# A second mixture's head in another order, and two mixtures that end by halves of the batches

### Which function is being tuned?

```python
def _L1_ffn_ref(x, Wg, gamma, beta, W1, b1, W2, b2):           # 8 experts, top 2, F = 512
    scores = xf @ Wg
    w, idx = jax.lax.top_k(scores, K)
    ...
    h = jax.nn.relu(jnp.einsum('end,edf->enf', normed, W1) + b1[:, None, :])
    out = jnp.einsum('enf,efd->end', h, W2) + b2[:, None, :] + xf[None, :, :]
    y = jnp.einsum('ne,end->nd', cw, out)

def _L2_ffn_ref(x, norm_g, norm_b, slot_g, slot_b, scale, slot_embeds, Wg, bg, Wu, bu, Wd, bd):
    x = _layernorm(x, norm_g, norm_b)                          # 16 experts, 64 slots, F = 256
    se = _layernorm(slot_embeds, slot_g, slot_b) * scale
    logits = jnp.einsum('bnd,esd->bnes', x, se)
    dispatch = jax.nn.softmax(logits, axis=1)                  # over the tokens
    combine = jax.nn.softmax(logits.reshape(x.shape[0], x.shape[1], -1), axis=-1)
    slots = jnp.einsum('bnd,bnes->besd', x, dispatch)
    gate = jax.nn.gelu(jnp.einsum('besd,edf->besf', slots, Wg) + bg[None, :, None, :], approximate=False)
    up = jnp.einsum('besd,edf->besf', slots, Wu) + bu[None, :, None, :]
    eout = jnp.einsum('besf,efo->beso', gate * up, Wd) + bd[None, :, None, :]
    return jnp.einsum('bns,bso->bno', combine, eout)
...
x = x + _L1_ffn_ref(_layernorm(x), ...)
x = x + _L2_xattn_ref(ctx_1024, _layernorm(x), ctx_1024, ...)  # attention "a2"
x = x + _L2_ffn_ref(_layernorm(x), ...)
x = x + _L3_xattn_ref(_layernorm(x), ctx_1024, ctx_1024, ...)  # attention "a3"
```

### What does the change do?

On ScalarE three chunks of exponentials run before the first copy, and the later ones stand between the copies and the stores of slots. On TensorE four chunks of logits run ahead instead of three. On VectorE the copies and stores stand one place earlier or later. The second layers of m1's last expert, and the products that end m2, run for batches 0 and 1 first and then for 2 and 3; behind each half VectorE adds to x and makes the statistics, GpSimd the power and VectorE the normalized half for the attention that follows (`begin`, `spreads`, `normed`). The attention's own norm is gone. The counts of the semaphores follow and are left out here.

```diff
--- before.py
+++ after.py
...
@@ -482,7 +482,9 @@
             def attention(stage, bias):
                 v = turn(stage)
-                rstd(v, "at")
+                for h in range(2):
+                    pool.wait_ge(sem["at_mv"], v("at_mv", 3 * h + 3))
+                    pool.tensor_tensor(ARS[:, 2 * h:2 * h + 2], AVE[:, 2 * h:2 * h + 2], EXPO[:, 0:2], ALU.pow).then_inc(sem["at_rs"], 1)
                 pool.wait_ge(sem["at_xn"], v("at_xn", NB))
                 pool.tensor_tensor(X[:, :, :], X[:, :, :], BC[:, bias, :].unsqueeze(1).to_broadcast([128, NB, D]),
...
@@ -761,16 +763,22 @@
                     act.activation(SLS[:, 2 * k:2 * k + 2, 0, :], bank(SLOTS[k % 2]).rearrange("p (a n) -> p a n", a=2),
                                    ACT.Identity, bias=vec("norm_b")).then_inc(sem["m2_sh"], 1)
-                exps(0)
-                exps(1)
-                for k in range(8):
-                    if k + 2 < 8:
-                        exps(k + 2)
-                    if k % 2 == 0:
-                        turned_even(k)
-                    if k >= 1:
+                for k in range(3):
+                    exps(k)
+                for k in range(0, 4, 2):
+                    turned_even(k)
+                    if k:
                         slots_high(k - 1)
-                slots_high(7)
+                    exps(k + 3)
+                    slots_high(k)
+                    exps(k + 4)
+                turned_even(4)
+                slots_high(3)
+                exps(7)
+                slots_high(4)
+                turned_even(6)
+                for k in range(5, 8):
+                    slots_high(k)
                 def slots_out(k):
...
@@ -888,6 +896,30 @@
                 src, high_half, low_half = piece(p)
                 dve.scalar_tensor_tensor(low_half, src, WS, high_half, ALU.mult, ALU.subtract).then_inc(by("wl"), 1)
+            def begin(v, done, h):
+
+                for b in (2 * h, 2 * h + 1):
+                    dve.wait_ge(sem[done], b + 1)
+                    last = dve.bn_stats(AST[:, b, :], X[:, b, :])
+                last.then_inc(sem["at_mv"], 1)
+
+            def spreads(v, h):
+
+                dve.wait_ge(sem["at_mv"], v("at_mv", 3 * h + 1))
+                dve.memset(PASS[:, 2:3], 0.0)
+                for b in (2 * h, 2 * h + 1):
+                    last = dve.bn_aggr(AMV[:, b, :], AST[:, b, :])
+                last.then_inc(sem["at_mv"], 1)
+                dve.wait_ge(sem["at_mv"], v("at_mv", 3 * h + 2))
+                dve.tensor_scalar(AVE[:, 2 * h:2 * h + 2], AMV[:, 2 * h:2 * h + 2, 1], LN_EPS, None, ALU.add).then_inc(sem["at_mv"], 1)
+
+            def normed(v, h):
+
+                dve.wait_ge(sem["at_rs"], v("at_rs", h + 1))
+                for b in (2 * h, 2 * h + 1):
+                    dve.tensor_scalar(AN[:, b, :], X[:, b, :], AMV[:, b, 0:1], ARS[:, b:b + 1], ALU.subtract,
+                                      ALU.mult).then_inc(sem["at_xn"], 1)
+
             def a1():
                 v = turn("a1")
                 x = X
...
@@ -1054,19 +1086,13 @@
                                                     x[:, b, :], ALU.mult, ALU.add)
                 last.then_inc(sem["a1_done"], 1)
-            def attention(stage, prev):
+            def attention(stage):
                 v = turn(stage)
                 x = X
                 def after(name, k=1):
                     dve.wait_ge(sem["at_" + name], v("at_" + name, k))
-                if prev:
-                    dve.wait_ge(sem[prev], 1)
-                stats(v, "at", 0, x, begun=prev is None)
-                if stage == "a2":
-                    low_piece(last_pieces()[1])
-                norm(v, "at", 0, x)
                 for h in range(2):
                     after("qh", h + 1)
...
@@ -1221,14 +1247,17 @@
                             last.then_inc(sem["m1_acc"], 1)
                         else:
                             for h in range(2):
-                                after("dn_ps", 4 * e + 4 + h)
+                                after("dn_ps", 4 * e + 1 + h)
                                 for b in (2 * h, 2 * h + 1):
                                     dve.scalar_tensor_tensor(x[:, b, :], bank((0, 3)[h], N * b, N * b + N), GATES[:, b, e:e + 1],
                                                              x[:, b, :], ALU.mult, ALU.add).then_inc(sem["m1_done"], 1)
-                                for b in (2 * h, 2 * h + 1):
-                                    after("done", b + 1)
-                                    last = dve.bn_stats(AST[:, b, :], x[:, b, :])
-                            last.then_inc(sem["at_mv"], 1)
+                                begin(turn("a2"), "m1_done", h)
+                                if h == 0:
+                                    spreads(turn("a2"), 0)
+                            normed(turn("a2"), 0)
+                            spreads(turn("a2"), 1)
+                            low_piece(last_pieces()[1])
+                            normed(turn("a2"), 1)
             def m2():
                 v = turn("m2")
...
@@ -1276,15 +1305,18 @@
                 for k in range(8):
                     largest(k)
                     kept(k)
+                    if k in (4, 6):
+                        turned_odd(k - 3)
+                    if k in (5, 7):
+                        slots_low(k - 5)
                     if k:
                         shares(k - 1)
-                    if k >= 3 and (k - 3) % 2 == 1:
-                        turned_odd(k - 3)
-                    if k >= 4:
-                        slots_low(k - 4)
+                    if k == 6:
+                        slots_low(1)
+                turned_odd(5)
                 shares(7)
+                slots_low(3)
                 larger(1)
-                turned_odd(5)
                 slots_low(4)
                 larger(2)
                 slots_low(5)
...
@@ -1326,15 +1358,17 @@
                         k = e - 7
                         dve.tensor_tensor(CTT[:, k, :, :], bank4(2), CTT[:, k, :, :], ALU.add).then_inc(sem["m2_lm"], 1)
-                after("cm_ps", 8)
                 for h in range(2):
-                    last = dve.reciprocal(NR2[:, 2 * h:2 * h + 2], PS[:, 2 + h, 0:2 * (D + 1)].rearrange("p (b n) -> p b n", b=2)[:, :, D])
-                step(last)
-                for b in range(NB):
-                    at = (D + 1) * (b % 2)
-                    last = dve.scalar_tensor_tensor(x[:, b, :], bank(2 + b // 2, at, at + D), NR2[:, b:b + 1],
-                                                    x[:, b, :], ALU.mult, ALU.add)
-                last.then_inc(sem["m2_done"], 1)
+                    after("cm_ps", h + 1)
+                    dve.reciprocal(NR2[:, 2 * h:2 * h + 2], PS[:, 2 + h, 0:2 * (D + 1)].rearrange("p (b n) -> p b n", b=2)[:, :, D]).then_inc(sem["m2_nr"], 1)
+                    after("nr", h + 1)
+                    for b in (2 * h, 2 * h + 1):
+                        at = (D + 1) * (b % 2)
+                        dve.scalar_tensor_tensor(x[:, b, :], bank(2 + h, at, at + D), NR2[:, b:b + 1],
+                                                 x[:, b, :], ALU.mult, ALU.add).then_inc(sem["m2_done"], 1)
+                    begin(turn("a3"), "m2_done", h)
+                    spreads(turn("a3"), h)
+                    normed(turn("a3"), h)
             def m3():
                 v = turn("m3")
...
@@ -1800,14 +1834,21 @@
                             if c == 0 and e >= 3:
                                 after("acc", e - 2 + (e > 4))
-                            after("ring", 4 * (e - 1) + c + 1)
-                            for h in range(2):
-                                k = (0, 3)[h] if e == E1 else (4, 0)[(e - 1) % 2]
-                                for b in (2 * h, 2 * h + 1):
-                                    last = mm(bank(k, N * b, N * b + N), HID[:, c, N * b:N * b + N], W2[:, e - 1, c, :],
-                                              start=(c == 0 and b in ((0, 2) if e == E1 else (0,))),
-                                              stop=(c == 3 and b in ((1, 3) if e == E1 else (3,))))
-                                if h or (e, c) == (E1, 3):
+                            if e < E1:
+                                after("ring", 4 * (e - 1) + c + 1)
+                            if e < E1:
+                                for b in range(NB):
+                                    last = mm(bank((4, 0)[(e - 1) % 2], N * b, N * b + N), HID[:, c, N * b:N * b + N], W2[:, e - 1, c, :],
+                                              start=(c == 0 and b == 0), stop=(c == 3 and b == 3))
+                                last.then_inc(sem["m1_dn_ps"], 1)
+                            elif c == 3:
+                                for h in range(2):
+                                    for i in range(4):
+                                        if h == 0:
+                                            after("ring", 4 * (e - 1) + i + 1)
```

(39 more changed lines are left out.)

### What did one profiled run look like?

How to read it: one execution, slowest core, us unless ns; L and a number is a source line. 1 busy time by engine, 2 the same in 40 slices (tenths; PEclk the granted TensorE clock), 3 DMA queues, 4 the chain that set the end, 5 groups by cost and what they waited for, 6 DMA issues and landing times.

```text
span 344.5 us, 6774 instructions; the slowest of 8 cores (339.8 to 344.5 us)
## 1 busy us (share of the span) xinstructions
PE 283.7 (82%) x2662; PEld 199.5 (58%) x2662; DVE 221.4 (64%) x562; ACT 178.6 (52%) x362; POOL 123.1 (36%) x135
## 2 busy tenths in 40 slices
PE   1768498779999998889786577899988779799993
PEld 1545146346888884446633466678885468556663
DVE  2597864474778665656645757767824664667996
ACT  2221231825888873457417655375680489245652
POOL 3326194064000003066233330645521168136563
PEclk9987879999999999999678988699999955589999
DMA  8994000023066630000000000000000000000000
GB/s 167 310 328 152 1 0 1 2 91 156 17 229 244 229 139 0 2 2 3 3 0 0 0 2 0 0 3 5 2 2 0 2 2 2 3 0 1 2 2 30
DMA packets 3590, 18.38 MB, mean 53 GB/s; under 512 B 823, under 2 KB 1119, under 8 KB 2023
## 3 DMA queue, kind: packets, MB, share of 16 engines
q1 hardware_dynamic: 3415, 17.71, 15.7%
q10 hardware_dynamic: 144, 0.25, 0.2%
HBM read 17.69 MB, written 0.26 MB: 52 GB/s over the span
## 4 chain that ended last, share of the span: by engine, by line
PE 61%; DVE 21%; ACT 6%; POOL 5%; issue 4%; DMA 2%; SPq 0%; DVEq 0%; ACTq 0%; POOLq 0%
PE PS L1807 8%; PE PS L1893 3%; PE PS L1427 3%; DMA ROW<-in_rows 2%; DVE MA L1097 2%; PE PS L1857 2%; PE PS L1940 2%; PE PS L1431 2%; PE PS L1956 2%; PE PS L1798 2%; PE PS L1408 2%; PE PS L1952 2%; PE PS L1953 2%; PE PS L1794 2%; PE PS L1795 2%
## 5 line engine op out<-in xcount | busy, mean ns | idle before, releaser
L399 POOL TENSOR_TENSOR ARS<-AVE,EXPO 128x4 f32<-128x4 f32 x8 | 8.5, 1064 | 76.9 <-DVE AVE L870 76.9
L495 POOL TENSOR_TENSOR MA<-MA 120x1024 f16<-120x1024 f32 x12 | 26.2, 2188 | 26.8 <-ACT MA L687 26.8
L1807 PEld LDWEIGHTS PS<-W,MA 128*128 128x128 f32 x256 | 33.0, 192 | 4.0
L1807 PE MATMUL PS<-W,MA 128*128 128x128 f32 x256 | 33.1, 275 | 0.0
L710 ACT ACTIVATE MA<-PS,B1P 128x512 f32<-128x512 f32 x32 | 21.8, 681 | 8.4 <-PE PS L1807 5.0
L1097 DVE TENSOR_REDUCE MA<-PS 128x4 f32<-128x480 f32 x32 | 19.5, 652 | 9.9 <-PE PS L1660 9.8
L539 POOL TENSOR_TENSOR MA<-MA 128x512 f16<-128x512 f32 x16 | 18.6, 1161 | 16.4 <-ACT MA L827 16.4
L1427 PE MATMUL PS<-SELX 128*128 128x512 f16 x78 | 23.2, 438 | 1.3 <-ACT SET L637 1.3
L550 ACT ACTIVATE ANT<-PS 128x256 f32<-128x256 f32 (+2 forms) x15 | 6.4, 426 | 31.1 <-PE PS L1617 13.8
L681 ACT ACTIVATE MA<-PS 120x1024 f32<-120x1024 f32 x16 | 16.4, 1024 | 7.0 <-PE PS L1694 6.0
L687 ACT ACTIVATE MA<-PS 120x1024 f16<-120x1024 f32 x16 | 16.3, 1017 | 0.0
(11 more groups left out here) (368 smaller groups left out, 886.8 us busy)
## 6 DMA issues: line engine op xcount, KB each, us to landing
AA<-in_split SPq DMA_DIRECT2D x9, 1024.0 KB, 5.1
W<-in_w SPq DMA_DIRECT2D x2, 2048.0 KB, 19.2
MA<-in_mid SPq DMA_DIRECT2D x1, 1216.0 KB, 11.4
ROW<-in_rows SPq DMA_DIRECT2D x1, 512.0 KB, 8.1
SELX<-in_select SPq DMA_DIRECT2D x1, 512.0 KB, 17.8
EAR<-in_early SPq DMA_DIRECT2D x1, 384.0 KB, 5.7
X<-in_x SPq DMA_DIRECT2D x1, 256.0 KB, 3.4
LAT<-in_late SPq DMA_DIRECT2D x1, 256.0 KB, 16.8
```

The source lines that it names most:

```text
L495: pool.tensor_tensor(ETL[u % 3][0:S2], ET[u % 2][0:S2], ETH[u % 3][0:S2], ALU.subtract).then_inc(sem["at_etl"], 1)
L1807: last = mm(bank(k, N * b, N * b + N), HID[:, c, N * b:N * b + N], W2[:, e - 1, c, :], start=(c == 0 and b in ((0, 2) if e == E1 else (0,) ...
```

### How fast was the old version?

| what | us |
|---|---|
| median of 3 runs (lowest to highest) | 346.76 (345.5 to 347.05) |
| profiled execution, its own time | 346.35 |
| its span on core 0, the slowest (all cores: 339.8 to 344.5) | 344.5 |
| TensorE, VectorE, ScalarE, GpSimd busy | 283.7, 221.4, 178.6, 123.1 |
| TensorE's clock granted on core 0, mean | 0.906 of full |

### Did it help?

Change in run time: -2.7%.

The kernel takes 337.19 us after the change (336.62 to 337.37), against 346.6 us before: a ratio of 0.9725, 95% interval 0.9703 to 0.9747, or 9.4 us less. The span of the slowest core fell from 344.5 to 334.8 us.

What follows compares the result with a forecast made beforehand. No engine was taken as full in the head; each waits for a loop through all. Head 5.5 us, second mixture's end about 1 and first's about 0.4 were summed to -6.9, giving 339.9 us, range 336.5 to 343.8.

Steps and rivals of the forecast that it cites:

- the head is a loop through all engines, and the fourth chunk opens it: Head of the second mixture: no engine is full, each waits for a loop; four chunks instead of three shorten it.
- The 2.4 us named for chunk 3: Head of the second mixture: chunk 3's logits, run ahead of the first transposes, are there about 2.4 us earlier.
- The step from chunk to chunk: Head, chunks 4 to 7: from 3.5 to some 2.6 to 2.9 us a chunk, 2.5 to 3.5 us gained.
- hops between engines: Head of the second mixture: allowance for which the gain was counted as 5.5 us, less than the sum of its parts.
- The tail behind the last maximum: End of the head: TensorE waited 2.42 us for an odd copy VectorE put late; about 1 us should go.
- The head as a whole: Second mixture, ahead of the first Gelu: 5.5 us gained in all, with the expert loop just starting earlier.
- The end of the second mixture: Half the products hide the first half's norm, warming matmuls still precede the transposes; second half's norm ends about 1 us earlier.
- The end of the first mixture: Behind the first mixture: GpSimd's two powers and VectorE's own queue leave a gain of about 0.4 us.
- The way in which it could have been slower: Expert loop: denser head leaves TensorE at the lower clock, stretched matmuls cost 8 us, time 348 us; slower had chance 0.05.

### Why was the prediction right, and where its sum was not?

The main cause of the 9.4 us is one move on TensorE: the logits of a fourth chunk go ahead of the first transposes. With that move alone in the kernel before, the time was 340.26 us, a ratio of 0.9818, and the head of the second mixture (from its first logits to the first Gelu) went from 33.66 to 27.67 us on the median of the eight cores. With the rest of the change but without that move, the ratio was 1.0011. Three rows of the kernel before, on core 0 (L1408 the first transposes, L1838 chunk 3's logits, L747 the first exponential of chunk 7):

```profile
183.67 0.80 PE L1408 MATMUL PS<-EAR,MA 128*128 128x128 f32 x4 [2.54 <-POOL MA L520]
184.26 1.92 PE L1838 MATMUL PS<-MHT,SET 128*128 128x512 f32 x2
...
201.63 0.37 ACT L747 ACTIVATE MA<-PS,NM 128x128 f32<-128x128 f32 x1 [1.50 <-DVE AA L1248]
```

- **That the head is a loop through all engines, and the fourth chunk opens it: right.** The logits of chunk 3 needed only a free PSUM bank, but started at 184.26, behind transposes for which TensorE had waited 2.54 us on GpSimd; VectorE then waited 2.32 us for them, and not at all after the change. The Trainium skill, "PSUM — Partial Sum Buffer", section "Engine vs sequencer instructions", says that matmuls start and complete in program order and that the other three compute engines' queues are strictly first in, first out; the trace agrees, as these logits ran only behind the transposes that stand before them.
- **The 2.4 us named for chunk 3: measured 2.37 (7.86 to 5.49 behind the first logits), in part by luck.** On the cores of the old kernel that kept the upper clock, and on all eight when matmuls whose results nobody reads were put into TensorE's waits, chunk 3's maximum stood at 6.90. So the order gives 1.41 us, and the rest is the lower clock, at which the logits of the row above took 1.92 us instead of 1.02.
- **The step from chunk to chunk, said to fall to 2.6 to 2.9 us: mis-sized.** It fell from 3.54 to 2.29, so chunks 4 to 7 gave 5.0 us instead of the 2.5 to 3.5 named. The prediction added up lengths of records, 2.7 us for a chunk on TensorE; from start to start a round of logits, transposes and slots takes 0.86 + 0.44 + 0.89 = 2.19. Then it took another part off "for hops between engines", and the measured step left no room for one: after the change ScalarE was busy for 7.33 of 7.64 us between the maxima of chunks 4 and 7, with a round on it (four exponentials 1.36, store 0.57, half of a copy 0.24) of 2.2 us from start to start. The Trainium skill, "TensorE: Matmul & The Clock Gate", section "Step-by-step: what each phase is for", says that the next matmul is started while the one before it drains, so that a spacing is shorter than a length; the trace agrees, with logits of 1.02 us that are followed after 0.86.
- **The tail behind the last maximum, said to lose 1 us since an odd copy on VectorE came late: right as a mechanism, wrong as a stage.** From the first exponential of chunk 7 to the first Gelu the time fell from 10.53 us (cores at the upper clock) to 9.75, and with VectorE's old order beside the fourth chunk it stayed at 10.5. But ScalarE, now the fullest engine, starts these exponentials 1.98 us behind chunk 7's maximum (194.70 - 192.72) instead of 1.32 (201.63 - 200.31), so the tail only went from 11.85 to 11.73 on the median core. The prediction had no term for that backlog. The long transposes behind TensorE's wait of 2.42 us, 1.08 us on core 0, were a matter of the clock: cores 2 and 3, at the upper level, took 0.63 there.
- **The head as a whole, counted as 5.5 us: 7.3 on the median core, 8.7 on the slowest.** This is the term that was off most. Of the 8.7, 2.1 are the clock: with 26 such matmuls put into TensorE's waits in the old order the granted clock in the head was 1.00 instead of 0.90 and the head took 32.99 us instead of 35.11, yet the kernel's time did not move (0.9991). So a higher clock is something that the denser order brings along, not its cause: at the upper clock the old order still takes 33.0 us on all eight cores and the new one 26.4. Of these 6.6 us chunk 3 has 1.4, the four steps 5.1 and the tail 0.1, against the 2.4, 2.5 to 3.5 and 1 of the prediction: errors of opposite sign, so that its total came this close in part by luck.
- **VectorE's new order: counted in the tail alone, and it depends on the fourth chunk.** Beside the fourth chunk it is worth 1.29 us of the head (27.68 to 26.39). Without it, it costs: with only three chunks ahead and the halves in, the ratio was 1.0011, while with both old orders and the halves it was 0.9939, a difference of some 2.5 us, part of which may be the lower clock that all eight cores had in that head (0.87 to 0.95 granted).
- **The end of the second mixture, said to give about 1 us: 1.35 on the median core, with hardly a difference among the eight.** Half of the products do hide the first half's norm, and the 14 warming matmuls do stand ahead of the transposes, as said. What was left out is that behind the last products only half the work remains: GpSimd's power takes 0.70 us on 128x2 and 1.02 on 128x4, and two batches are normalized in 0.60 instead of four in 1.11.
- **The end of the first mixture, said to give 0.4 us: 1.10 on the median core.** The same omission. The second power took 1.07 us where the one of before took 1.39, and 0.60 us of normalizing stand behind it instead of 1.11. Both ends by halves, alone, had a ratio of 0.9939: 2.1 us.
- **The way in which it could have been slower, TensorE at the lower clock in the expert loop: did not happen.** From the first Gelu to the first product it took 40.79 us after and 41.07 before, at a granted clock of 0.92 to 1.00 after and 0.92 to 0.96 before.

So the direction, the place and the main mechanism were right, the 339.9 us were 2.7 too many, and five terms of the sum were off: the steps and the two ends by halves too small, chunk 3 (at an equal clock) and the tail too large.

### What carries over to other kernels?

When several engines pass chunks around and none of them is full, look for the instruction that needs nothing but a free buffer and yet stands behind one that waits: moving it ahead as far as there are free buffers can shorten the loop: here, with the fourth of four banks used ahead, from 3.54 to 2.49 us a chunk with the same instructions. Size the new step by the fullest engine from start to start, not by adding the lengths of records, and ask what that engine, once full, makes late behind the loop. An order that was tuned on one engine belongs to the orders on the others; a rearrangement that helps beside one may cost microseconds beside another, so put it back part by part.

### What did the runs show of the hardware that was not expected?

TensorE's clock differed from core to core and from run to run with the same instructions: of eight cores that run the same old head, two stayed at the upper level of 2.4 GHz (33.0 us) and the others fell to the lower one of 1.2 GHz for parts of it (up to 35.4 us), and core 0, which took 35.11 us there, took 32.99 with the same order of the head in the kernel that has only the halves. The old head has TensorE waits of up to 2.54 us; with 26 matmuls put into them all eight cores stayed at the upper level. The Trainium skill, "TensorE: Matmul & The Clock Gate", section "What's actually happening", says that the clock is set by how busy TensorE has been; the trace agrees, with a granted clock of 0.90 in the old head of one core and of 1.00 once the waits were partly filled.

GpSimd's power took 1.02 us on 128x4 and 0.70 on 128x2, so halving the data saved only a third of its time.
